# Attention written out for all 64 pairs of head groups, in place of a loop over batches that each engine runs

### What is the reference?

```python
def _L0_xattn_ref(q, k, v, start_pos, mask):      # N_KV_HEADS = 8, N_REP = 4, HEAD_DIM = 64
    xq = q.reshape(b, s, N_KV_HEADS, N_REP, HEAD_DIM)
    xk = k.reshape(b, t, N_KV_HEADS, HEAD_DIM)
    xv = v.reshape(b, t, N_KV_HEADS, HEAD_DIM)
    scores = jnp.einsum('bsgrd,btgd->bgrst', xq, xk) / math.sqrt(HEAD_DIM)
    scores = scores + mask
    probs = jax.nn.softmax(scores.astype(jnp.float32), axis=-1).astype(q.dtype)
    out = jnp.einsum('bgrst,btgd->bsgrd', probs, xv)
    return out.reshape(b, s, N_HEADS * HEAD_DIM)
...
x = x + jnp.tanh(g_xattn[0]) * _L0_xattn_ref(_layernorm(x, axis=-1), ctx_1024, ctx_1024, 0, mask_SxS2_ff0)
x = x + jnp.tanh(g_ffn[0]) * _L0_ffn_ref(_layernorm(x, axis=-1), L0_ffn_up, L0_ffn_down, L0_ffn_perm)
```

### Which lines change?

The helper that runs the periods of an engine no longer builds a loop. It calls `period` 65 times with plain numbers, so every engine's program holds each period in full, with waits on constants and fixed addresses. The order of instructions on each engine, their tiles and their semaphores are the same. The `sem_inc` on the `..._passed` semaphores stay.

```diff
-        def all_periods(eng, period):
-
-            for u in range(NPAIR):
-                period(u, u)
-            with eng.Fori(1, B - 1) as b:
-                for n in range(NPAIR):
-                    period(b * NPAIR + n, n)
-            for n in range(NPAIR):
-                period(PAIRS - NPAIR + n, n)
-            period(PAIRS, 0)
+        def all_periods(period):
+
+            for u in range(PAIRS + 1):
+                period(u, u % NPAIR)
...
-            all_periods(sp, period)
+            all_periods(period)
...
-            all_periods(pool, period)
+            all_periods(period)
...
-            all_periods(pe, period)
+            all_periods(period)
...
-            all_periods(act, period)
+            all_periods(period)
...
-            all_periods(dve, period)
+            all_periods(period)
```

### Where does the old version spend its time?

One profiled execution on the slowest core, in us unless ns is written; L12 is line 12 of the kernel. 1 busy time (PEld: TensorE's weight loads), 2 busy tenths in 40 slices (PEclk: granted clock), 3 DMA queues, 4 the chain that ended last, 5 costly groups with the idle time before them and its releaser, 6 DMA issues. The chain is left out here.

```text
span 3059.3 us, 75613 instructions
## 1 busy us (share of the span) xinstructions
PE 2656.6 (87%) x23812; PEld 1952.5 (64%) x23812; DVE 2230.9 (73%) x4099; ACT 1921.7 (63%) x3679; POOL 1407.6 (46%) x1055
## 2 busy tenths in 40 slices
PE   4999999999999999999999999964888888888654
PEld 3666666666666666666666666643777777777544
DVE  3877767778677786776867868752899999999521
ACT  3777766767667676676766767742556556565411
POOL 3544444443444444343443435435676766767200
PEclk9999999999999999999999999986999999999866
DMA  7131332313323133232332323113222222221399
GB/s 114 39 69 40 69 56 53 58 40 69 61 48 59 40 68 64 46 63 43 62 64 44 63 46 63 40 41 88 75 110 79 86 87 77 110 79 72 123 363 331
DMA packets 607469, 244.99 MB, mean 80 GB/s; under 512 B 448880, under 2 KB 597232, under 8 KB 599280
## 3 DMA queue, kind: packets, MB, share of 16 engines
q1 hardware_dynamic: 597104, 152.08, 24.1%
q0 software_dynamic: 4608, 58.72, 4.8%
q10 hardware_dynamic: 5376, 29.37, 2.5%
HBM read 151.99 MB, written 88.11 MB: 78 GB/s over the span
## 5 line engine op out<-in xcount | busy, mean ns | idle before, releaser
L622 DVE CUSTOM_DVE_ANT_0 neg_scores<-s_ps,mask_sb 128x750 f32<-128x750 f32 x896 | 810.9, 936 | 479.8 <-PE s_ps L430 473.2
L541 ACT ACTIVATE probs_t<-pt_ps 125x384 f32<-125x384 f32 x1344 | 605.4, 484 | 463.3 <-PE pt_ps L440 458.6
L469 PE MATMUL o_ps<-probs_t,values 125*64 125x512 f32 (+1 forms) x3072 | 690.6, 565 | 1.0 <-ACT probs_t L541 1.0
L440 PEld LDWEIGHTS pt_ps<-ident,probs_b 64*125 64x125 f32 x5376 | 333.5, 186 | 369.3 <-issue 369.3
L372 POOL TENSOR_TENSOR att<-att,row_inv 128x512 f32<-128x512 f32 (+1 forms) x128 | 123.8, 967 | 810.1 <-DVE row_inv L648 740.7
L532 ACT ACTIVATE probs_a<-neg_scores,neg_max 128x750 f32<-128x750 f32 x448 | 412.0, 920 | 97.2 <-DVE neg_max L622 90.4
L985 ACT ACTIVATE hid<-up_ps 128x896 f32<-128x896 f32 x256 | 235.4, 920 | 363.5 <-PE up_ps L950 338.4
L1010 DVE TENSOR_TENSOR hid_lo<-hid,hid_hi 128x896 fp32r<-128x896 f32 x256 | 419.0, 1676 | 44.2 <-ACT hid_hi L991 43.3
L440 PE MATMUL pt_ps<-ident,probs_b 64*125 64x64 f32 x5376 | 396.9, 279 | 53.1 <-issue 35.4
L532 ACT ACTIVATE probs_b<-neg_scores,neg_max 128x750 f32<-128x750 f32 x448 | 407.8, 910 | 32.9 <-DVE neg_max L622 32.0
L440 PE MATMUL pt_ps<-ident,probs_a 64*125 64x64 f32 x5376 | 373.4, 271 | 41.6 <-ACT probs_t L541 37.3
(11 more groups left out here) (81 smaller groups left out, 4094.7 us busy)
## 6 DMA issues: line engine op xcount, KB each, us to landing
x_raw<-in_x_dram SPq DMA_DIRECT2D x256, 112.0 KB, 3.0
x1t_scratch<-x1t_sb SPq DMA_DIRECT2D x128, 224.0 KB, 3.2
z_in<-zt_scratch SPq DMA_DIRECT2D x28, 1024.0 KB, 16.6
out_dram<-z_out ACTq DMA_DIRECT2D x112, 256.0 KB, 6.3
values<-in_ctx_dram SPq DMA_DIRECT2D x64, 375.0 KB
keys<-in_ctx_dram SPq DMA_DIRECT2D x256, 92.0 KB
keys<-in_ctx_dram SPq DMA_DIRECT2D x256, 1.8 KB
w_raw<-in_L_ffn_up_dram SPq DMA_DIRECT2D x16, 256.0 KB, 2.7
```

What stands on the lines that cost most here:

```text
L440: last = pe.transpose(pt_ps[pt_bank(gg, half)][0:TT, t * DH:(t + 1) * DH], src[rows, t * TT:(t + 1) * TT], ident[rows, rows])
L469: last = pe.matmul(o_ps[rows, 0:width], values[slot][:, t, rows], probs_t[c][gg][:, :, t, :], start=(t == 0), stop=(t == NT - 1))
L541: act.activation(probs_part(j, gg, half), turned_part(gg, half), ACT.Copy).then_inc(pt_act, 1)
L622: dve.tensor_tensor_reduce(out=neg_scores[gg][:, :], in0=s_ps[gg][:, 0:T], in1=mask_sb[:, j, :], scale=-1.0, scalar=3.0e38, op0=ALU.add, o ...
```

### How fast was the old version?

| | before |
|---|---|
| median of three runs | 3060.98 us (3060.85 to 3061.52) |
| the profiled execution, its own time | 3061.09 us |
| its span in the profile | 3059.3 us |
| instructions in the span | 75613 |
| TensorE matmuls, busy, share of the span | 2656.6 us, 87% |
| VectorE | 2230.9 us, 73% |
| ScalarE | 1921.7 us, 63% |
| GpSimd | 1407.6 us, 46% |
| mean granted clock of TensorE | 0.949 |
| transfers of instructions (two queues) | 3.39 MB and 1.43 MB |

### What was expected?

TensorE was taken to bound the attention stage; 13 jumps back at 7.9 us (103 us) or 8.3 us (108 us), taken as 105 us off the kernel before, gave 2956 us, range 2938 to 2982.

### Did it help?

The kernel now needs 4.2% less time.

| | before | after |
|---|---|---|
| median | 3061.25 us (3060.85 to 3067.69) | 2936.18 us (2930.15 to 2937.29) |
| ratio to before, 95% interval | | 0.9583 (0.9565 to 0.9601) |
| span of the profiled execution | 3059.3 us | 2934.6 us |
| instructions in the span | 75613 | 66646 |

The change made the kernel 125 us faster, more than the 105 us forecast and just past the lower end of the range (2938 us). From the page of the kernel after: the size of the program that ran, the engines' line, the granted clock in 40 slices, and the two queues that bring instructions.

What follows compares the result with a forecast made beforehand.

Steps and rivals of the forecast that it cites:

- That TensorE sets the pace: Attention stage: TensorE is busy 115.91 of 120.00 us in straight code, so any stop or slowing lengthens the stage one for one.
- The price of a jump: End of a loop iteration: TensorE idle 3.7 us plus 4.2 us of low clock, about 7.9 us per jump back.
- That there are 13 jumps, and that entry and exit cost nothing: Loop over batches: fourteen iterations have 13 jumps back; entering and leaving the loop cost nothing.
- That 65 periods of straight code would not starve the engines of instructions: Attention written out: rival had over 1.6 us starvation for each of 64 periods, ending near 3070 us; slower given 0.03.
- the list of what the change would take away: Whole kernel: only the 13 jumps back were priced, taken as 105 us; no arithmetic added, feed-forward and final transpose untouched.
- The second reading: Loop iteration from 1127: 10.03 matmuls per us against 10.73 in straight code, so 8.3 us less each, 108 us for 13.
- That feed-forward is untouched: Feed-forward stage behind attention: the change was said to leave it, like the final transpose, untouched.

Runs made afterwards that it cites:

- the second trace of the kernel after: The changed kernel run once more without an edit: 2936.34 us, ratio 0.9575 to the kernel before.

### Why was the prediction right in its cause and too small in its sum?

**The main cause is the jump back, of TensorE above all.** Each time TensorE jumped back to the start of the loop's body, which is one batch, its instructions had to be brought in anew: 13 blocks of 16 KB in every iteration after the first, where a batch written out takes 10 or 11. Its branch took 3.3 to 3.9 us when it jumped and 79 ns when it fell through; after five pairs of weight load and matmul it stood still again for 2.2 to 2.8 us; and behind that its granted clock was 0.50, which is 1.2 GHz, for 3.4 to 10.2 us, having been 1.00 before the gap. With one jump left in place of 13 (seven batches to an iteration) the fourteen looped batches took 1669.5 us, with six 1711.6 us, with all thirteen 1759.2 us, and written out 1639.5 us. The one jump alone cost 8.0 us. The thirteen come to 119.7 - 14 x 1.63 = 97 us, 7.5 us each, where 1.63 us is what counts and addresses in registers cost in a batch without a jump.

The 124.7 us that the traced execution became shorter are thus 97 us for the jumps and 23 us for the registers in the fourteen batches, and 9.8 us in the feed-forward stage, less 4.6 us of chance in the first batch and 0.2 us elsewhere.

By the Trainium skill (Runtime: NRT & Kernel Launch, Instruction fetch mechanics) instructions are prefetched in order in blocks of 16 KiB, and a taken branch to a page outside the two that are held stops the engine until that page is fetched; it also has TensorE's store at 128 KiB, four times that of most engines. The traces agree as to TensorE's blocks (172 transfers for 2.82 MB in the kernel after, 16 KB each) and as to the stop. The queue that serves the other engines moves 8 KB at a time, so for them the trace doesn't show the page's 16 KiB. No run here measures the size of a store. That the body is longer than what TensorE holds is therefore read from its being brought in whole each time. The traces also show the other side: in feed-forward, where TensorE's loops jump back as well, no block came in for it from about 160 to over 700 us into the stage, and the same kind of branch took 76 to 83 ns in the 16 cases where it fell through and 0.21 to 0.23 us in the 32 where it jumped:

```profile
L797 PEldq COMPARE_BRANCH  x48: 76/208/231, 2121.5 to 2868.6; - x48
```

**Step by step.**

- That TensorE sets the pace, so that its lost time counts one for one: right. Written out, it is busy 118.26 of 120 us.
- The price of a jump, forecast at 7.9 us from 3.7 us idle and 4.2 us of low clock: right but for 0.4 us on average (7.5 us measured). It isn't a constant: the clock was low for 7.9 us on average in the kernel before, and for 10.2 us behind each jump with two batches to an iteration, where a jump cost 8.3 us ((36.1 - 30.1) + (31.8 - 29.5), from the lengths of the periods).
- That there are 13 jumps, and that entry and exit cost nothing: right. A compare and branch that isn't taken took 78 ns, and fourteen of them left the fourteen batches at 1638.4 us.
- That 65 periods of straight code would not starve the engines of instructions: right. That rival left no sign in the trace; TensorE's longest wait in the written-out stretch from 200 to 1900 us is 0.2 us.
- **The step that failed is the list of what the change would take away: it held the jumps alone, and put everything else at nothing.** Two terms were missing, 23 us of registers and 9.8 us of feed-forward. Counts and addresses kept in registers slow every period, jump or not: 1.63 us a batch, 23 us over the fourteen, measured on batches without a jump near them. Part of it stood in a row before: TensorE waited 107 times, 0.33 us each, for ScalarE's copies of the turned probabilities, and has 116 gaps of 0.21 us after. With one jump in fourteen batches, TensorE was idle 2.2% of a long stretch without a jump (762.47 busy of 780 us), and 1.5% in the kernel after (118.26 of 120 us): by an estimate that is about 1 us of the 1.63 us a batch. What makes up the rest isn't shown. ScalarE's sequencer ran 2491 single register operations before and 531 after. Where TensorE alone had registers, a middle period was 0.07 us longer than in the kernel after; where the other four had them and TensorE had none, 0.25 to 0.27 us; together 0.32 to 0.34, nearly the 0.36 of the full loop.
- The second reading, 8.3 us an iteration by matmuls per us, compared the loop with a stretch that it took for straight code, 1830 to 1960 us. TensorE's last branch of the loop is at 1912.6 us, so most of that stretch is the loop itself, slowed by its registers: 878 matmuls in 82.6 us, 10.6 per us, ahead of the branch, and 524 in 47.4 us, 11.1 per us, behind it. The other stretch, 50 to 170 us, lies mostly in the first batch, which is slower than the middle ones (118.2 against 117.1 us). So it set a straight batch at 118.7 us. It takes 117.1 us, which the time from one instruction to its like a batch later would have told. That the two readings came out close to each other was no check on the missing term.
- **That feed-forward is untouched was true of its code and wrong for its time.** It took 784.0 us before and 774.2 us after. With the fourteen looped batches at -119.7 us and the first batch at +4.6 us alone, the span would have come 115 us down, inside the range; these 9.8 us took it out. Neither term does it alone: without the registers' 23 us the kernel after would have taken about 2959 us.

On the feed-forward stage, what is shown: it took 774.2, 777.2 and 776.6 us in the three traces where all engines but TensorE had attention written out, and 783.1 to 784.5 us in the five others, a kernel written out but for fourteen idle compares among them. VectorE's subtraction for the low half of the hidden values has two main lengths, 1.1 us and 2.0 us. Each of the slow ones, in every trace, runs at the same time as work of GpSimd for at least 0.5 us, 1.7 us on average (the fast ones 0.6 us, in part because they are shorter); there are 152 slow ones of 256 before, and 143 and 139 in the two traces after. The means (us busy, ns of one):

```profile
L1010 DVE TENSOR_TENSOR hid_lo<-hid,hid_hi 128x896 fp32r<-128x896 f32 x256 | 419.0, 1676 | 44.2 <-ACT hid_hi L991 43.3
```

```profile
L1004 DVE TENSOR_TENSOR hid_lo<-hid,hid_hi 128x896 fp32r<-128x896 f32 x256 | 409.9, 1641 | 47.0 <-ACT hid_hi L985 45.7
```

That is before, then after: 9.1 us less of busy time on the engine that is busiest in this stage. It doesn't measure the stage one for one: in the second trace of the kernel after this instruction's mean was 1623 ns, 13 us less in all, and the stage was 7.4 us shorter. By the Trainium skill (SBUF — State Buffer, Who interferes with whom) a VectorE instruction with two inputs in SBUF, as this one has, contends with a GpSimd instruction that reads SBUF; the trace agrees so far as the overlap goes. What stays open is why VectorE and GpSimd fall into the better of two rhythms when their attention code is written out. No block of instructions came in through most of the stage, in either kernel, so fetching at every jump isn't the cause. The few blocks of the other engines that do come in have other times in the three shorter stages (the last at 205 to 207 us into the stage) than in the five longer ones (the last at 690 to 769 us), a sign that the code is cut into blocks at other places; neither that nor a different state in which the stage is entered was tried.

**Whose jump it is.** TensorE's alone is enough: with TensorE looping and the other four engines written out, the fourteen batches took 1758.4 us, not a microsecond better than with all in loops. With TensorE written out and the other four looping they took 1693.9 us, 54.4 us more than with no loop at all, some 3.2 us for each jump of the others. VectorE stood still up to 4.4 us at each end of an iteration there, and ScalarE 1.8 us, behind which TensorE waited 1.2 to 1.5 us. In the full loop these stops lie under TensorE's longer one and cost nothing of their own. The low clock behind TensorE's jumps also lasted longer where it alone looped, 10.2 us each against 7.9 us on average, and took up what the other engines' registers had cost; why isn't known. The prices of the two groups of engines (118.9 us and 54.4 us) therefore don't add up to 119.7 us, and a fix of the wrong one buys nothing.

### What carries over to other kernels?

Where the engine that sets the pace runs a loop with a long body, look at its branch instruction in the trace: here 3.5 us in place of 0.2 us went with a body that was fetched anew each time, and the clock that dropped behind the gap cost as much again. Fewer and longer iterations bring most of the gain if the program must stay short (seven batches to an iteration kept 90 of the 120 us in attention), but start with the pacing engine, since written-out code on the others alone brought nothing there. To price a change, measure from one instruction to its like a whole iteration later, with and without the suspected stop, and list every cost of the loop, registers included.

### What did the runs show of the hardware that I had not expected?

- A wait that the list puts down to another engine can be for the waiting engine's own instructions: TensorE's 13 waits "for ScalarE's exponentials" (17.7 us) stayed (18.2 us) when ScalarE no longer looped, and went when TensorE's loop did.
- A program written out in full fetches less than its loop: 2.82 and 0.84 MB against 3.39 and 1.43 MB, with 8967 fewer sequencer instructions.
- The first batch, the same code in every kernel, takes 117.6 to 123.3 us. In the two slowest cases (122.8 and 123.3) the record of the clock begins with 1.00 at 65.4 and 65.9 us of the span, in the three fastest (117.6, 117.8 and 118.2) at about 50 us: up to 5.7 us of chance in any comparison of single executions.
